# Gated scan, last steps: who weighs the third tile, and how its cells are summed

**Trace summary.** The page is one execution under the profiler, slowest core; times in us unless marked ns, Lnnn a source line. Parts: engine busy times, 40 slices in busy tenths (PEclk is TensorE's granted clock), DMA queues, the critical chain, the costliest instruction groups (busy, mean ns, idle before and its releaser), DMA issues. The chain is left out here.

```text
span 690.6 us, 19989 instructions; the slowest of 8 cores (685.7 to 690.6 us)
## 1 busy us (share of the span) xinstructions
PE 476.1 (69%) x8188; PEld 350.9 (51%) x8188; DVE 507.3 (73%) x1440; ACT 329.2 (48%) x914; POOL 224.9 (33%) x325
## 2 busy tenths in 40 slices
PE   3899566878677656887788779975244568973154
PEld 1587224754466323674467445652244568973024
DVE  4896799668966379768977657857846773695787
ACT  1632566556662047555945367852414463322114
POOL 4911595039941065005501100001112362263110
PEclk9899898999799578999889659997568665555566
DMA  7008100000000000000000000000000000000000
GB/s 194 2 4 244 74 1 1 2 1 1 2 1 1 0 1 1 2 1 1 1 2 2 0 1 3 1 2 0 0 1 0 0 4 0 0 0 0 0 0 16
DMA packets 4688, 9.81 MB, mean 14 GB/s; under 512 B 786, under 2 KB 2580, under 8 KB 4500
## 3 DMA queue, kind: packets, MB, share of 16 engines
q1 hardware_dynamic: 4628, 9.04, 4.6%
HBM read 8.78 MB, written 0.26 MB: 13 GB/s over the span
## 5 line engine op out<-in xcount | busy, mean ns | idle before, releaser
L1966 PE MATMUL P<-turnt,wqkv 32*32 32x17 f32 x3840 | 58.1, 208 | 4.3 <-issue 4.3
L1966 PEld LDWEIGHTS P<-turnt,wqkv 32*32 32x32 f32 x3840 | 57.0, 149 | 4.6 <-issue 4.6
L860 ACT ACTIVATE arena<-P,small 128x128 f32<-128x128 f32 x128 | 45.1, 379 | 15.0 <-DVE small L727 14.7
L237 POOL TENSOR_TENSOR small<-small,minus_half 128x4 f32<-128x4 f32 x7 | 7.1, 1016 | 118.9 <-DVE small L1103 110.7
L928 POOL TENSOR_TENSOR small<-small,minus_half 128x1 f32<-128x1 f32 x16 | 8.8, 553 | 109.8 <-DVE small L754 109.4
L1402 ACT ACTIVATE arena<-P,small 128x128 f32<-128x128 f32 (+3 forms) x64 | 30.2, 525 | 13.6 <-DVE small L1329 13.2
L1949 PE MATMUL P<-feedT,gwa 128*128 128x128 f32 x136 | 25.0, 369 | 16.5 <-DVE arena L1804 15.9
L1820 DVE STREAM_TRANSPOSE wqkv<-arena 128x512 f32<-128x512 f32 x30 | 20.9, 703 | 20.9 <-PE P L1966 20.8
L1895 ACT ACTIVATE turnt<-P 128x136 f32<-128x136 f32 x56 | 15.6, 282 | 37.8 <-PE P L1966 33.9
L1949 PEld LDWEIGHTS P<-feedT,gwa 128*128 128x128 f32 x136 | 24.2, 281 | 17.5 <-DVE arena L1804 16.5
L953 PE MATMUL P<-wqkv,feedT 128*128 128x512 f32 x32 | 23.4, 822 | 13.3 <-ACT arena L853 7.9
(11 more groups left out here) (352 smaller groups left out, 1502.6 us busy)
## 6 DMA issues: line engine op xcount, KB each, us to landing
wqkv<-in_L_ffn_wqkv SPq DMA_DIRECT2D x1, 1536.0 KB, 9.2
gwa<-in_gates_a SPq DMA_DIRECT2D x1, 1088.0 KB, 9.3
turnt<-in_rope SPq DMA_DIRECT2D x2, 512.0 KB, 10.3
w<-in_L_ffn_w SPq DMA_DIRECT2D x1, 682.0 KB, 10.6
fw<-in_routed_w SPq DMA_DIRECT2D x2, 320.0 KB
bf_tables<-in_bf_tables SPq DMA_DIRECT2D x1, 544.0 KB, 8.4
wwo<-in_window_wo SPq DMA_DIRECT2D x1, 512.0 KB, 10.4
masks<-in_masks SPq DMA_DIRECT2D x1, 384.0 KB, 5.7
```

The source lines that it names most:

```text
L860: ins = eng.activation(two("p", b, 1024)[:, KEYS * h:KEYS * h + KEYS], bank(0, 4 + 2 * b + h // 4)[:, KEYS * (h % 4):KEYS * (h % 4) + KEYS ...
L1966: ins = eng.matmul(bank_[rows, b], ring_gates[rows, k, TILE_BLOCKS * a + b], ring_factor[rows, k, TILE_BLOCKS * a + b], start=False, stop= ...
```

**Old kernel.**

- time, 3 executions: 692.0, 692.34, 708.08 us; median 692.34
- the profiled execution: 692.4 us; its slowest core, core 2, has a span of 690.6 us
- spans of the 8 cores: 685.7 to 690.6 us
- mean granted TensorE clock: 0.796 on one die, 0.802 on the other
- busy share of the span on core 2: VectorE 73%, TensorE 69%, ScalarE 48%, GpSimd 33%
- 634 to 639 us on core 2: VectorE busy 4.76 of 5 us, GpSimd 4.43, TensorE 0, clock 0.50
- 639 to 649 us on core 2: VectorE busy 8.99 of 10 us, GpSimd 0, TensorE 1.59, clock 0.50

**Reference program.**

```python
h = _rmsnorm(x, norm_w)
v = (h @ W_v.T).reshape(B, T, H, M)
gates = jax.nn.softmax((h @ W_a.T).reshape(B, T, H, M, M + 1), axis=-1)
a0 = gates[..., 0]
A = gates[..., 1:]
u_t = a0 * v                                       # moved to time first
def step(state, inp):
    At, ut = inp
    new = jnp.einsum('bhij,bhj->bhi', At, state) + ut
    return (new, new)
...
h_out = jnp.moveaxis(ys, 0, 1).reshape(B, T, D)
return x + h_out @ W_out.T
```

**Patch.** VectorE weighs the third tile right after `select 2`, ahead of `row 28`; GpSimd has no `weigh 2` any more. VectorE's `states 2` is gone: TensorE multiplies each of the 17 planes of weighed cells (128 x 128, one cell of every token, read from the prefix buffer with a stride of 17 elements) by the same output weights, and adds the 17 products up in PSUM. The other tiles are done as before.

```diff
@@ SCAN_ORDER, vector
-... select 2, row 28, step 28, row 29, step 29, row
-30, step 30, row 31, add 0, add 1, select 3, weigh 3, states 2, states 3, add 2, add 3
+... select 2, weigh 2, row 28, step 28, row 29, step 29, row
+30, step 30, row 31, add 0, add 1, select 3, weigh 3, states 3, add 2, add 3
@@ SCAN_ORDER, pool
-... copied 25, copied 26, copied 27, weigh 2
+... copied 25, copied 26, copied 27
@@
+        SUMMED_BY_PRODUCTS = 2
@@ counts
-                | {k: TILES for k in (... "start_chosen", "states", "out")} \
+                | {k: TILES for k in (... "start_chosen", "out")} | {"states": TILES - 1} \
@@ Scan.tensor
                 for j in range(TILES):
-                    done("states", j)
+                    if j == SUMMED_BY_PRODUCTS:
+
+                        done("weighed", vector_weighed.index(j))
+                        cells = g_prefix[:, blocks_of(j)].rearrange("p b t c -> p (b t) c")
+                        for c in range(CELL):
+                            ins = eng.matmul(P[:, j, T * j:T * j + T], cells[:, :, c], gwo[:, :], start=c == 0, stop=c == CELL - 1)
+                        ins.then_inc(signals["out"], 1)
+                        continue
+                    done("states", min(j, TILES - 2))
                     eng.matmul(P[:, j, T * j:T * j + T], statesT[:, T * j:T * j + T], gwo[:, :], start=True, stop=True).then_inc(signals["out"], 1)
```

More of the change, by code:

```diff
@@ L1745, in hybrid_layers @@
                 "turned 26, states 0, turned 27, turned 28, turned 29, step 16, row 17, step 17, row 18, step 18, row 19, step 19, row 20, step 20, row 21, step 21, "
-                "row 22, step 22, row 23, step 23, row 24, step 24, row 25, step 25, row 26, step 26, row 27, step 27, select 2, row 28, step 28, row 29, step 29, row "
-                "30, step 30, row 31, add 0, add 1, select 3, weigh 3, states 2, states 3, add 2, add 3",
+                "row 22, step 22, row 23, step 23, row 24, step 24, row 25, step 25, row 26, step 26, row 27, step 27, select 2, weigh 2, row 28, step 28, row 29, step 29, row "
+                "30, step 30, row 31, add 0, add 1, select 3, weigh 3, states 3, add 2, add 3",
             "pool": "scaled 0, scaled 1, scaled 2, scaled 3, input 0, input 1, input 2, scaled 4, scaled 5, input 3, scaled 6, copied 0, input 4, scaled 7, copied 1, input "
@@ L1771, in hybrid_layers @@
                 | {"prefix_product": TURNS * PRODUCTS_OF_TURN, "prefix_copied": TURNS * (LATER - 1)} \
-                | {k: TILES for k in ("projected", "last_kept", "ends_kept", "start_halved", "start_chosen", "states", "out")} \
+                | {k: TILES for k in ("projected", "last_kept", "ends_kept", "start_halved", "start_chosen", "out")} | {"states": TILES - 1} \
                 | {"row_turned": BLOCKS - 1, "block_ended": BLOCKS - 1, "cleared": 2, "weighed_pool": len(pool_weighed), "weighed": len(vector_weighed)}
```

**Outcome.** The kernel now needs 0.75% less time.

The changed kernel took 686.01, 686.76, 686.97 and 688.14 us, median 686.87. Its ratio to the kernel before is 0.9925, with a 95% interval of 0.9898 to 0.9952: 5.2 us less than 692.34, between 3.3 and 7.1. The kernel before, measured beside it, took 692.0, 692.34, 708.02 and 708.08 us.

What follows compares the result with a forecast made beforehand. The prediction took VectorE to bound the kernel where the change acts. A stall removed (1.6 us) and one sum of 2.37 us less made 4.0 us together, so 692.34 would become 688.3 us, range 686.8 to 690.0.

Steps and rivals of the forecast that it cites:

- VectorE bounds the stretch: Core 2, scan's walk to last add: VectorE busy almost without a gap, TensorE idle, next stage waiting for that add.
- GpSimd's pass stalls one small step of VectorE, and VectorE's own pass costs less than the stall; 1.6 us gained: Third tile's weighing: a 0.20 us step lasts 4.33; with VectorE weighing in 2.43 it ends near 637.0, not 638.5.
- One sum of 2.37 us less: Scan's end: one of two VectorE sums goes; last tile's sum ends near 643.9 instead of 647.85.
- The 17 products take 6.60 us and end 0.7 us before the last tile's sum: TensorE, third tile: begun at 636.5, they end near 643.2, off the path if they keep their pace; slack called thin.
- The rival in which the stride doubles the time of all the products: Third tile's strided weights load half as fast: products take 13.2 us, kernel about 694 us; no separate chance given.
- a higher clock: TensorE, at work during the scan's end, may be granted more than 0.50, shortening the last product by some tenths.
- The tenths that it thought possible after the scan: Transposes after the last product might shorten by some tenths if TensorE is granted more than the 0.50 clock.
- The sum: Scan's end: 1.6 us from the stall and one sum of 2.37 us, together 4.0 us less.
- The absolute time: Whole kernel: 688.3 us, 4.0 us less than 692.34.

**Why the prediction was right in its mechanism, and where its terms were off.**

The change took 4.1 us out of the scan's end on every core (14.96 us to 10.84, from the start of the third tile's weighing to the end of the last add), because VectorE no longer stands still beside a pass of GpSimd and sums one tile less; that is the main cause of the measured gain: 687.1 us against 691.7 in undisturbed medians, ratio 0.9925 with an interval of 0.990 to 0.995. The prediction had 4.0 us less, 688.3 us, with a range from 686.8 to 690.0; the first median, 686.87, lies at its lower edge. One step of it failed, the time of the added products, and one effect was counted as nothing.

- **VectorE bounds the stretch.** Right. It shows as busy 4.76 of 5 us while GpSimd weighs (4.1 of them are the stall, which the trace draws as work), with TensorE idle, and what was taken off it shortened the stretch.
- **GpSimd's pass stalls one small step of VectorE, and VectorE's own pass costs less than the stall; 1.6 us gained.** Right. The step took 4.33 us beside a pass of 4.43, 2.21 us beside a pass cut to half (2.31), and 0.19 us with no pass beside it. With VectorE weighing and nothing else changed, the stretch was 13.33 us, 1.63 less. The Trainium skill, SBUF — State Buffer, section "Who interferes with whom", says that VectorE and GpSimd share a pair of ports under an exclusive lock, and that a VectorE instruction with two SBUF inputs contends with a GpSimd instruction that reads SBUF; the traces agree, with 4.33 us for a step of 0.20.
- **One sum of 2.37 us less.** Nearly right in size: 2.20 us. The last sum ends 4.88 us after the start of the last tile's weighing instead of 7.08. One sum is 2.32 us less (2.42 instead of 4.74), and the sum begins 2.46 us after the weighing's start instead of 2.34; no run shows why. With the products alone, and GpSimd still weighing, the stretch was 12.85 us, 2.11 less.
- **The 17 products take 6.60 us and end 0.7 us before the last tile's sum.** This step failed. They took 7.81 us and ended 0.34 us after it, so they came onto the chain of waits, and VectorE waited 0.39 us for them. The 6.60 had been read from 17 products with contiguous weights, whose last records ran at a granted clock of 1.00 (10 records in the microsecond in which the clock rose, 6 or 7 in each before). With contiguous weights in this very place the products took 6.70 us. At a clock of 0.50 the stride costs little (23 records in 5.47 us instead of 5.28); at 1.00 seven contiguous records took 0.94 us and seven strided ones 1.71. So the strided products missed what the higher clock gives, and that is 0.9 of the 1.1 us between 6.70 and 7.81. The rival in which the stride doubles the time of all the products, to 13.2 us, did not come true; near to double was only the time of the records at 1.00.
- **Why that miss cost nothing.** With contiguous weights the stretch was 10.82 us against 10.84. The last tile's own product must follow its sum either way, and while the 17 products ran the granted clock rose from 0.50 to 1.00. At 1.00 this product took 0.39 us right behind the strided products and 0.49 behind the contiguous ones, where TensorE had stood idle before it, instead of 0.79; and the last add ends 0.89 us after the last sum instead of 1.18. The prediction had named a higher clock as possible, and counted nothing for it. The tenths that it thought possible after the scan did not come: the clock fell back to 0.50 before TensorE's first work of the next stage, which still takes 0.58 us.
- **The sum.** The terms measured are 1.63, 2.20 and 0.29, which make 4.12; the prediction had 1.6 and 2.4. That 4.0 came so near to 4.1 is partly luck: the sum was taken 0.17 us too large, and the 0.29 us that the last product and the wait behind the sum became shorter was not in it.
- **The absolute time.** 688.3 was taken from 692.34, the median of three executions; 19 undisturbed ones of the kernel before centre on 691.68. That is 0.7 of the 1.2 to 1.4 us between the forecast and the measured 686.87 and 687.09. The mean over all cores fell by 4.4 us, of which the traces show 3.9 (4.1 in the stretch, less 0.2 after it). The remaining 0.5 us is no larger than the scatter of these means allows, and stays open. The centre of the ratio, 5.2 us less, is not borne out by any stretch of the trace, while its interval, from 3.3 us on, holds what is.

**What to carry to other kernels.**

When an instruction of VectorE takes twenty times its usual length, and ends with a GpSimd pass, suspect that the pass holds it, and test it by making the pass shorter. If it does, moving the pass to VectorE can shorten the work of VectorE itself, if VectorE's pass costs less than the stall (here 2.43 against 4.1 us). When an idle engine takes over a sum, compare its end with the end of what it should hide behind, by a duration with the same access pattern and the same granted clock; here 0.7 us of planned slack became 0.34 us of lateness. In a program on 8 cores whose slowest core sets the time, compare the changed stretch on every core, since here cores that run the same code reached it up to 5 us apart.

**What the runs showed of the hardware.**

A large transpose of VectorE, with one SBUF input, is not held by GpSimd's pass, while a product of two SBUF inputs is. The timeline of core 2 of the kernel before, at the first tile's weighing:

```profile
606.82 4.49 POOL L1789 TENSOR_TENSOR arena<-arena 128x2176 f32<-128x2176 f32 x1 [0.84 <-DVE arena L1841]
...
607.89 0.71 DVE L1820 STREAM_TRANSPOSE wqkv<-arena 128x512 f32<-128x512 f32 x1 [0.90 <-PE P L1966]
...
608.53 5.05 DVE L1789 TENSOR_TENSOR arena<-arena 128x2176 f32<-128x2176 f32 x1
...
611.24 2.62 POOL L1935 COPY arena<-turnt 128x272 f32<-128x272 f32 x1
```

The transpose keeps its 0.71 us in the middle of the pass. VectorE's weighing of the second tile takes 5.05 us instead of 2.43: it ends 2.3 us after GpSimd's pass does (613.58 against 611.31), so about one pass of its own later. The copy of GpSimd behind it then takes 2.62 us instead of 0.42 and ends 0.28 us after VectorE's pass, so VectorE's pass holds GpSimd as well.

Weights read with a stride of 17 fp32 elements set a pace of their own. In the changed kernel the starts of the records of the 17 products lie 0.22 us apart, at a clock of 0.50 and of 1.00 alike. With contiguous weights in the same place they lie 0.21 us apart at 0.50 and 0.11 us at 1.00. The table by stretches for core 4 of the kernel with contiguous weights has 11 records touching 2 us at 0.50 and 20 at 1.00, where the strided ones show 6 in each microsecond at 1.00:

```profile
631.00:633.00 2.00, 2.00 (x11) 2.00 (x11) 0.50 0.00 0
634.00:636.00 2.00, 2.00 (x20) 1.99 (x18) 1.00 0.00 0
```

So the stride costs 4% at 0.50 and takes away what the higher clock would give. The Trainium skill, Advanced Engine Details and Errata, section "SBUF Cachelines", says that reads of which each falls into another line of 16 bytes pay a penalty. A stride of 68 bytes is such a read, and the trace agrees in direction: the penalty is 0.01 us for a record at 0.50 and 0.11 at 1.00.
